# Segment maxima subtracted from PSUM by halves, rows weighed during the splitting, and half of the sum one-hots made by ScalarE

### What is the reference?

```python
e = jnp.einsum('ehd,hd->eh', act, att)
m = jax.ops.segment_max(e, dst, num_segments=n)
p = jnp.exp(e - m[dst])
denom = jax.ops.segment_sum(p, dst, num_segments=n)
alpha = p / (denom[dst] + 1e-16)
out = jax.ops.segment_sum(alpha[..., None] * xl[src], dst, num_segments=n)
```

### What was edited?

The maxima are subtracted from the scores straight out of PSUM, in two halves of two heads each, and ScalarE takes its exponentials in the same halves; the exponential of the negated maxima reads PSUM too. The clamp of the maxima at zero moves into the operation that joins the two scans. The flags of the segments' last edges are turned earlier and copied by ScalarE. VectorE weighs the first two pairs before the splitting and two more during it. ScalarE makes the one-hots of every odd pair, with an absolute distance and a rectified one minus it. TensorE starts the row sums of the first four pairs without the parts, and adds their parts behind them; in the loop the order within a pair is rows, rows, parts, parts instead of rows, parts, rows, parts. The semaphores' declarations are left out here.

```diff
@@ -220,6 +220,7 @@
         tile_no = ty[:, 400:400 + STEPS]
         chosen = ty[:, 600:600 + 2 * STEPS].rearrange("p (g s) -> p g s", g=2)
         wide_onehot = ty[:, 0:8 * BN].rearrange("p (s u n) -> p s u n", s=4, u=2)
+        sum_distance = msg[:, 1, 2 * ROW - 2 * BN:2 * ROW].rearrange("p (u n) -> p u n", u=2)
         inside = ty[:, 40:40 + STEPS]
         inside2 = ty[:, 40 + STEPS:40 + 2 * STEPS]
...
@@ -289,6 +292,12 @@
         def row_at(base, offset, size):
             return in_bytes(base)[:, bass.ds(offset, size * WORD)].bitcast(fp32)
+        def by_half(view):
+            return view.rearrange("p (q u) h -> p h u q", u=2)
+        def edge_max(n):
+            return bank[n][:, 0:2 * STEPS].rearrange("p (h u q) -> p h u q", h=2, u=2)
         sums_all = psum[0:BN, 0:5, :].rearrange("p a b -> p (a b)")
         parts_all = xr_all[:, STEPS * EXT:STEPS * EXT + STEPS * PARTS // 2]
@@ -570,18 +579,48 @@
                 act.wait_ge(pairs_ready, n + 1)
                 nc.scalar.activation(m_e[:, 2 * n:2 * n + 2, :], bank[n][0:PAIRS, :].rearrange("p (h e) -> p h e", h=2),
                                      ACT.Copy).then_inc(pairs_copied, 1)
-            act.wait_ge(exp_in, 1)
-            nc.scalar.activation(extras[:, :, 0:H], score[:, :, :], ACT.Exp).then_inc(exp_done, 1)
-            nc.scalar.activation(extras[:, :, H:2 * H], extras[:, :, H:2 * H], ACT.Exp, scale=-1.0).then_inc(exp_done, 1)
-            for n, ready in enumerate((exp_done, shifted)):
-                act.wait_ge(ready, 1)
-                nc.scalar.activation(parts[:, :, n * H:(n + 1) * H], extras[:, :, n * H:(n + 1) * H],
-                                     ACT.Copy).then_inc(parts_hi, 1)
+            act.wait_ge(max_ready, 1)
+            act.wait_ge(flags_turned, 1)
+            nc.scalar.activation(parts[:, :, 2 * H].rearrange("p (q u) -> p u q", u=2),
+                                 bank[2][:, 0:STEPS].rearrange("p (u q) -> p u q", u=2), ACT.Copy).then_inc(flags_ready, 1)
+            act.wait_ge(max_turned, 2)
+            for n in range(2):
+                act.wait_ge(exp_in, n + 1)
+                nc.scalar.activation(extras[:, :, 2 * n:2 * n + 2], score[:, :, 2 * n:2 * n + 2], ACT.Exp).then_inc(exp_done, 1)
+            for n in range(2):
+                nc.scalar.activation(by_half(extras[:, :, H + 2 * n:H + 2 * n + 2]), edge_max(n), ACT.Exp,
+                                     scale=-1.0).then_inc(last_done, 1)
+            act.wait_ge(exp_done, 2)
+            nc.scalar.activation(parts[:, :, 0:H], extras[:, :, 0:H], ACT.Copy).then_inc(parts_hi, 1)
+            act.wait_ge(shifted, 1)
+            nc.scalar.activation(parts[:, :, H:2 * H], extras[:, :, H:2 * H], ACT.Copy).then_inc(parts_hi, 1)
             for n in range(2):
                 act.wait_ge(parts_rest, n + 1)
                 nc.scalar.activation(parts[:, :, EXT + n * H:EXT + (n + 1) * H], rests[n], ACT.Copy).then_inc(parts_mid, 1)
+            def sum_onehots(i, g, k):
+                number = g if i is None else 4 * i + g
+                at = 2 * g * WORD
+                if k:
+                    act.wait_ge(sum_onehot, k if i is None else 2 * i + k)
+                for u in range(2):
+                    rel_one = row_at(rel_all, at + u * WORD if i is None else i * (8 * WORD) + at + u * WORD, 1)
+                    done = nc.scalar.activation(sum_distance[:, u, :], count_row[:, 0:BN], ACT.Abs, bias=rel_one, scale=-1.0)
+                done.then_inc(sum_apart, 1)
+                act.wait_ge(sum_apart, k + 1 if i is None else 2 * i + k + 1)
+                if i is not None or g >= 4:
+                    act.wait_ge(step_summed, number - 3)
+                nc.scalar.activation(wide_onehot[:, g % 4, :, :], sum_distance, ACT.Relu, bias=1.0,
+                                     scale=-1.0).then_inc(sum_onehot, 1)
+            sum_onehots(None, 1, 0)
+            sum_onehots(None, 3, 1)
+            with act.Fori(0, PAIRS // 4 - 1) as i:
+                sum_onehots(i, 5, 2)
+                sum_onehots(i, 7, 3)
+            sum_onehots(None, PAIRS - 2, 2 * (PAIRS // 4))
             def attended_out(b):
@@ -964,7 +1003,7 @@
             link(nc.vector.tensor_scalar(carry[:, 8:12], bank[5][0:PAIRS, 0:H], carry[:, 4:5], None, ALU.add))
             link(nc.vector.tensor_scalar(carry[:, 12:16], bank[5][0:PAIRS, H:2 * H], carry[:, 5:6], None, ALU.add))
-            link(nc.vector.tensor_tensor(m_fwd, m_fwd, m_bwd, ALU.max))
+            link(nc.vector.scalar_tensor_tensor(m_fwd, m_fwd, 0.0, m_bwd, ALU.max, ALU.max))
             for in_segment, first in ((first_segment, 8), (last_segment, 12)):
                 for h in range(H):
                     mark(nc.vector.scalar_tensor_tensor(m_fwd[:, h, :], in_segment, carry[:, first + h:first + h + 1],
@@ -972,36 +1011,17 @@
                 settle()
             nc.vector.memset(wait_taker[:, 1:2], 0.0).then_inc(max_ready, 1)
-            dve.wait_ge(max_turned, 1)
             for n in range(2):
-                for h in range(2):
-                    mark(nc.vector.tensor_scalar(
-                        extras[:, :, H + 2 * n + h].rearrange("p (q u) -> p u q", u=2),
-                        bank[n][:, h * STEPS:(h + 1) * STEPS].rearrange("p (u q) -> p u q", u=2), 0.0, None, ALU.max))
-            for flags in (extras, parts):
-                mark(nc.vector.tensor_copy(flags[:, :, 2 * H].rearrange("p (q u) -> p u q", u=2),
-                                           bank[2][:, 0:STEPS].rearrange("p (u q) -> p u q", u=2)))
-            settle()
-            nc.vector.tensor_tensor(score[:, :, :], score[:, :, :], extras[:, :, H:2 * H], ALU.subtract).then_inc(exp_in, 1)
-            dve.wait_ge(exp_done, 2)
-            nc.vector.tensor_tensor(extras[:, :, H:2 * H], extras[:, :, H:2 * H],
-                                    extras[:, :, 2 * H:EXT].broadcast_to([P, STEPS, H]), ALU.mult).then_inc(shifted, 1)
-            for n in range(2):
-                dve.wait_ge(parts_hi, n + 1)
-                nc.vector.tensor_tensor(rests[n], extras[:, :, n * H:(n + 1) * H], parts[:, :, n * H:(n + 1) * H],
-                                        ALU.subtract).then_inc(parts_rest, 1)
-            for n in range(2):
-                dve.wait_ge(parts_mid, n + 1)
-                nc.vector.tensor_tensor(parts[:, :, EXT + (2 + n) * H:EXT + (3 + n) * H], rests[n],
-                                        parts[:, :, EXT + n * H:EXT + (n + 1) * H], ALU.subtract).then_inc(parts_ready, 1)
+                dve.wait_ge(max_turned, n + 1)
+                nc.vector.tensor_tensor(by_half(score[:, :, 2 * n:2 * n + 2]), by_half(score[:, :, 2 * n:2 * n + 2]),
+                                        edge_max(n), ALU.subtract).then_inc(exp_in, 1)
             def weigh_source(i, g):
-                nc.vector.tensor_tensor(wide_onehot[:, g % 4, :, :], count_row[:, 0:BN].unsqueeze(1).broadcast_to([P, 2, BN]),
-                                        group_at(rel_all, i, g, 2).unsqueeze(2).broadcast_to([P, 2, BN]), ALU.is_equal)
+                if g % 2 == 0:
+                    nc.vector.tensor_tensor(wide_onehot[:, g % 4, :, :],
+                                            count_row[:, 0:BN].unsqueeze(1).broadcast_to([P, 2, BN]),
+                                            group_at(rel_all, i, g, 2).unsqueeze(2).broadcast_to([P, 2, BN]), ALU.is_equal)
                 def part(base, words):
                     at = g * 2 * words * WORD
@@ -1014,8 +1034,29 @@
                     part(ext_all, EXT).rearrange("p (u e) -> p u e", u=2)[:, :, 0:H].unsqueeze(3).broadcast_to([P, 2, H, D]),
                     ALU.mult).then_inc(weighted_ready, 1)
-            for g in range(4):
-                weigh_source(None, g)
+            def leave_rest(n):
+                dve.wait_ge(parts_hi, n + 1)
+                nc.vector.tensor_tensor(rests[n], extras[:, :, n * H:(n + 1) * H], parts[:, :, n * H:(n + 1) * H],
+                                        ALU.subtract).then_inc(parts_rest, 1)
+            def leave_last(n):
+                dve.wait_ge(parts_mid, n + 1)
+                nc.vector.tensor_tensor(parts[:, :, EXT + (2 + n) * H:EXT + (3 + n) * H], rests[n],
+                                        parts[:, :, EXT + n * H:EXT + (n + 1) * H], ALU.subtract).then_inc(parts_ready, 1)
+            dve.wait_ge(exp_done, 2)
+            weigh_source(None, 0)
+            weigh_source(None, 1)
+            dve.wait_ge(last_done, 2)
+            dve.wait_ge(flags_ready, 1)
+            nc.vector.tensor_tensor(extras[:, :, H:2 * H], extras[:, :, H:2 * H],
+                                    parts[:, :, 2 * H:EXT].broadcast_to([P, STEPS, H]), ALU.mult).then_inc(shifted, 1)
+            leave_rest(0)
+            leave_rest(1)
+            leave_last(0)
+            weigh_source(None, 2)
+            leave_last(1)
+            weigh_source(None, 3)
             with dve.Fori(0, PAIRS // 4 - 1) as i:
                 for g in range(4, 8):
```

(57 more changed lines are left out.)

### Where does the old version spend its time?

One profiled execution on the slowest core, in us unless ns is written; L12 is line 12 of the kernel. 1 busy time (PEld: TensorE's weight loads), 2 busy tenths in 40 slices (PEclk: granted clock), 3 DMA queues, 4 the chain that ended last, 5 costly groups with the idle time before them and its releaser, 6 DMA issues.

```text
span 654.7 us, 8364 instructions
## 1 busy us (share of the span) xinstructions
PE 550.3 (84%) x2264; PEld 383.1 (59%) x2265; DVE 527.1 (81%) x971; ACT 171.4 (26%) x407; POOL 185.3 (28%) x188
## 2 busy tenths in 40 slices
PE   1999687887787779984579999875789999999996
PEld 0788465666666667662268888633455555555552
DVE  4876859999988896555799999778999999999834
ACT  1011424444444454441200000012222222212210
POOL 0000577777777677771000000000000000000000
PEclk9999979999999999998579999976999999999999
DMA  9993435555555534441000059920001100111102
GB/s 242 237 238 86 122 102 150 156 159 155 150 153 144 136 103 123 108 108 31 0 0 0 0 130 248 268 75 1 0 0 32 32 22 10 32 32 32 31 31 64
DMA packets 33548, 61.28 MB, mean 94 GB/s; under 512 B 5103, under 2 KB 22124, under 8 KB 33522
## 3 DMA queue, kind: packets, MB, share of 16 engines
q1 hardware_dynamic: 25554, 38.85, 22.7%
q0 software_dynamic: 7968, 22.11, 12.6%
HBM read 50.20 MB, written 10.75 MB: 93 GB/s over the span
## 4 chain that ended last, share of the span: by engine, by line
PE 47%; POOL 25%; DVE 13%; issue 9%; DMA 4%; ACT 2%; SPq 1%; ACTq 0%; DVEq 0%; POOLq 0%
POOL arena L451 25%; PE psum L1361 14%; PE psum L1414 10%; PE psum L1434 8%; PE psum L1177 5%; PE psum L1394 4%; DMA arena<-xl_table,idx 3%; PE psum L1188 1%; PE psum L1403 1%; DVE arena L764 1%; DVE arena L765 1%; DVE arena L766 1%; DVE stats L1065 1%; DVE arena L756 1%; DVE q_max L753 1%
## 5 line engine op out<-in xcount | busy, mean ns | idle before, releaser
L451 POOL DMA_INDIRECT arena<-xl_table,idx x166 | 174.5, 1051 | 63.8 <-issue 50.3
L1256 PE MATMUL psum<-xr_all,onehotT 125*128 x332 | 93.2, 404 | 40.1 <-ACT onehotT L521 27.9
L1414 PE MATMUL psum<-arena 128*125 128x352 f32 x320 | 98.0, 465 | 0.8 <-ACT arena L604 0.8
L1361 PE MATMUL psum<-arena,scratch 128*125 (+1 forms) x332 | 92.1, 426 | 4.4 <-DVE arena L1012 4.4
L1256 PEld LDWEIGHTS psum<-xr_all,onehotT 125*128 125x128 f32 x332 | 57.3, 192 | 61.4 <-issue 54.2
L1262 PE MATMUL psum<-arena,slide 128*128 (+1 forms) x332 | 88.4, 386 | 1.4 <-DMA arena<-xl_table,idx 1.4
L459 POOL TENSOR_TENSOR r_y<-r_a,r_half 125x1 f32<-125x1 f32 x10 | 6.6, 658 | 290.8 <-DVE r_a L1070 290.8
L886 DVE SCALAR_TENSOR_TENSOR msg<-psum,att_row 128x512 f32<-128x512 f32 x83 | 56.3, 678 | 35.0 <-PE psum L1262 34.8
L1414 PEld LDWEIGHTS psum<-arena 128*125 128x125 f32 x320 | 60.8, 190 | 38.7 <-issue 6.8
L1262 PEld LDWEIGHTS psum<-arena,slide 128*128 128x128 f32 x332 | 63.3, 192 | 13.1 <-DMA arena<-xl_table,idx 2.6
L1361 PEld LDWEIGHTS psum<-arena,scratch 128*125 128x125 f32 x332 | 50.2, 192 | 18.6 <-issue 6.1
(11 more groups left out here) (222 smaller groups left out, 677.9 us busy)
## 6 DMA issues: line engine op xcount, KB each, us to landing
arena<-xT SPq DMA_DIRECT2D x5, 1000.0 KB, 18.3
arena<-x SPq DMA_DIRECT2D x5, 896.0 KB
arena<-x SPq DMA_DIRECT2D x1, 4480.0 KB
out<-arena SPq DMA_DIRECT2D x10, 448.0 KB
arena<-gu_table SPq DMA_DIRECT2D x1, 2816.0 KB, 38.1
arena<-xl_table,idx POOLq DMA_INDIRECT x166, 2.8
arena<-f_gu SPq DMA_DIRECT2D x5, 512.0 KB, 4.6
gu_table<-arena SPq DMA_DIRECT2D x5, 512.0 KB, 3.9
```

Source lines behind the costliest of these rows:

```text
L451: nc.gpsimd.indirect_dma_start(out=gathered[:, s, :], out_offset=None, in_=xl_table[:, :], in_offset=bass.IndirectOffsetOnAxis(ap=idx[:, s ...
L1256: mm(bank[2 + 2 * slot + u][:, 0:ROW], onehotT[:, slot, u, :], xr_all[0:BN, bass.ds(columns[u], ROW)], start=True, stop=False)
L1361: mm(sums_all[:, bass.ds(columns[u], HID)], wide_onehot[:, slot, u, :], part(arena[:, :], ROW)[:, 0:HID], start=False, stop=True, skip_gro ...
L1414: last = mm(bank[5 + half][0:BN, 0:INTER], xqT[:, k, :], gu_sb[:, k, half * INTER:(half + 1) * INTER], start=(k == 0), stop=(k == KC - 1))
```

### How fast was the old version?

| what | value |
|---|---|
| time, median of 3 runs | 656.47 us (656.33 to 657.33) |
| profiled execution, own time | 656.53 us |
| its span in the trace | 654.7 us |
| TensorE busy (PE) | 550.3 us, 84% of the span |
| VectorE busy (DVE) | 527.1 us, 81% |
| ScalarE busy (ACT) | 171.4 us, 26% |
| chain that ended last, share of TensorE | 47% |
| of that the row sums, L1361 | 14% of the span |
| L518 ACT, 125x256 absolute distance in the scoring stage | 472 ns |
| L521 ACT, 125x256 one-hot from it | 417 ns |

### What did the forecast say?

The prediction took TensorE to set the pace, busy 86.92 of 87.00 us in the loop before. Its sum was 656.47 - 4.4 (entry) - 0.7 (product order) = 651.4 us, range 648.6 to 653.4.

### Faster or slower?

| kernel | median of its runs | lowest to highest |
|---|---|---|
| before, beside these runs | 656.4 us | 656.05 to 657.33 |
| changed | 648.65 us | 647.95 to 651.17 |

What follows compares the result with a forecast made beforehand.

Steps and rivals of the forecast that it cites:

- Row sums start when the zero fills end, about 4.4 us earlier: Entry: with two pairs weighed before the splitting, row sums start as fills end, near 326.4 instead of 330.84 us.
- The split chain then has time; little or no stall: First four pairs: splitting into parts has the time of eight row products to finish, with little or no stall expected.
- The 4.2 us at clock 0.50 move along, neither shorter nor longer: Opening of the sums: the 4.2 us at granted clock 0.50 move with the earlier start, their length unchanged.
- The order rows, rows, parts, parts returns up to 0.05 us a pair; I count 0.7 us: Loop: one of two exposed loads per pair becomes bf16, 140 instead of 192 ns; up to 4 us, counted as 0.7.
- Moving every second one-hot to ScalarE is worth nothing: Loop: moving every second one-hot off VectorE frees an engine that does not set the pace; priced at nothing by itself.
- The forecast rival, ScalarE too slow: Loop: ScalarE's one-hots take 2.5 us against 2.2, losing 12 us, time about 664 us; slower by over 0.2% had 0.06.

### Why was the prediction right, and where its sum was off?

The main cause of the gain is that the segment sums start 4.71 us earlier behind the maxima, 8.10 instead of 12.81 us, since they now follow the zero fills without a wait for rows weighed behind the splits into parts; the second is the order of products in the loop, 1.99 us. Together with 0.29 us lost in the first four pairs, the changed stretch is 6.41 us shorter, of a measured 656.4 - 648.65 = 7.75 us. The other 1.34 us lie ahead of the stretch and behind it, where the change does next to nothing, and are within what these parts vary from one profiled execution to the next.

**Row sums start when the zero fills end, about 4.4 us earlier: right.** They start at 325.84 us, on the end of the fills, and came 4.71 us nearer to the maxima. Of the 0.3 us beyond the forecast 0.28 come from turning the flags of the segments' last edges earlier: in the kernel before that stood between the maxima and the fills,

```profile
319.31 0.49 PE L1340 MATMUL psum<-slide,seg_last 83*128 83x83 f32 x2
```

and the fills now begin 1.41 instead of 1.69 us behind the maxima. With the fp32 fills issued twice over, the start moved by 5.13 us, the length added. With the first pairs weighed behind the splitting again, TensorE waited 2.09 us for VectorE and the start moved by 2.17 us.

**The split chain then has time; little or no stall: right only with the halved subtraction, and half a step missing.** With one subtraction and one exponential over all heads put back, the start stayed at 8.10 us, but the second pair waited 2.32 us for ScalarE's one-hot and the first four pairs took 11.30 instead of 6.75 us. So the halves are worth 4.55 us beside the early weighing, 2.04 of them in TensorE's idle time and 2.51 in products at a lower clock, where the prediction gave them no price. What it missed is a stall behind the four pairs: 0.96 us, since all four slots now come free at once.

**The 4.2 us at clock 0.50 move along, neither shorter nor longer: wrong.** In the changed kernel the clock rose sooner, about 3.4 us behind the first row product instead of 4.3. Windows of the changed kernel, columns as above:

```profile
325.84:329.00 3.16, 3.16 (x9) 2.46 (x9) 2.65 (x5) 2.93 (x9) 0.00 (x0) 0.50 0.00 0
329.00:330.00 1.00, 1.00 (x6) 0.89 (x5) 0.00 (x0) 0.14 (x1) 0.00 (x0) 0.90 0.00 0
```

and of the kernel before, where the row products begin at 330.84:

```profile
335.00:336.00 1.00, 1.00 (x7) 0.84 (x6) 0.62 (x2) 0.00 (x0) 0.00 (x0) 0.91 0.00 0
```

TensorE was busy with the first four pairs for 5.79 us instead of 6.46, which pays 0.67 of the 0.96 us stall back; the stretch lost 0.29 us. From the pairs of the kernel before (2.12 us at clock 0.50, 1.08 at 1.00) an estimate gives 0.5 of the 0.67 us to the clock and the rest to the row products that now follow one another. No run ties the moment of the rise to one part of the change: in other runs with parts of it undone the clock rose 3.3 to 3.9 us behind the first row product, with the fills doubled 5.1 us, and with the undivided subtraction, where TensorE stood idle in between, 10.5 us. What sets it is open, and I count this part of the gain as luck.

**The order rows, rows, parts, parts returns up to 0.05 us a pair; I count 0.7 us: the mechanism right, the size off.** This is the term that was mis-sized. With the old order put back and all else changed, the loop took 85.67 us, as before the change (85.65), against 83.66. With the new order and all one-hots on VectorE it took 82.28 us. So the order is worth 3.4 us (85.65 - 82.28), 0.043 us for each of 79 pairs, close to the upper bound; 1.4 us of it are given back. The records agree with the way that was forecast: the second record of a row product starts 0.297 us behind the first where a parts product stands ahead of it and 0.216 us elsewhere, and the new order has one such place in a pair instead of two. That saves 0.08 us, of which 0.03 are lost behind the second parts product.

**Moving every second one-hot to ScalarE is worth nothing: wrong, it costs.** With VectorE making all one-hots the loop was 1.38 us shorter; VectorE's busy time then rose from 66.12 to 78.47 us of the loop and held TensorE up only once in the loop, for 0.41 us. The forecast rival, ScalarE too slow (651.4 and its 12 us make 663.4, not the 664 named), is not it: ScalarE and VectorE waited for TensorE to free slots, not the reverse, as the waits of the changed kernel show (engine, line, whom it waited for: us in total, times, longest).

```profile
ACT scratch L615 <- PE psum L1412: 35.7, 38, 2.3
DVE scratch L1022 <- PE psum L1412: 16.8, 37, 2.9
```

The cost is the wait that the second maker puts into TensorE's stream. With VectorE making all one-hots but TensorE still waiting for a second semaphore at every odd pair, the round of four pairs went back from 4.13 to 4.22 us on average and the loop to 84.18 us. Without the single early wait for VectorE (0.51 us there, 0.41 with the second wait gone, none in the changed kernel) the three loops take 83.67, 81.87 and 83.66 us: the second wait costs 1.80 us, ScalarE's work nothing.

The traces hold TensorE's register and branch instructions as well, which the views do not print, and they show how. The second wait adds two to the 24 of a round. In the changed kernel the first weight load of each of 18 rounds starts 0.05 us behind the end of the register instruction that waits for its rows: the instruction stream sets the round, at 4.22 us. Without the second wait the stream runs ahead of that load, by 0.05 us early in the loop and by 0.8 us late in it, and the products set the round, at 4.13 us. With the old order of products a round takes 4.33 us, more than the stream needs, and there the same wait cost nothing that shows (85.67 against 85.65 us).

In all, the entry came 0.3 us better than its term and the order 1.3 us better, the first four pairs lost 0.29 us that the sum had at nothing, and about 1.3 us came from outside the stretch, where it had no term. So the time ended at 648.65 us, 0.05 us inside the low edge of 648.6 to 653.4. The direction and the main cause were forecast; that the time fell just inside the range is luck.

### What carries over to other kernels?

Look for the engine that idles between two things that it could already do: here TensorE stood 4.36 us behind its fills, waiting for rows that VectorE weighed only behind the splits, though only the parts products need the splits. Weighing first, on a shorter way to the exponentials, and issuing the products that need less first took the wait away. Once the start hangs on something else (here the fills, which end 8.1 us behind the maxima), further shortening of the old chain does not move it, but it may still be needed by what follows, as the halved subtraction was. And do not move work off an engine that does not set the pace without counting what it adds to the one that does: a second maker means a second wait in that engine's instruction stream, and here, where that stream gained only some 0.06 us a round of four pairs on the products, the wait cost 0.1 us a round although the data was there.

### What did the runs show of the hardware?

The order of short and long products matters on TensorE. A pair with two row products (256 fp32 columns) and two parts products (25 bf16 columns) takes 1.082 us as rows, parts, rows, parts (85.65 / 79 is 1.084) and 1.032 us as rows, rows, parts, parts. Both have two loads behind a short product; in the second order one of these is the bf16 load, recorded at 138 instead of 191 ns. That the load's length makes the difference fits these numbers but is argued: the second order also changes between fp32 and bf16 products twice in a pair instead of four times, and no run separates the two. The Trainium skill says on the page "TensorE: Matmul & The Clock Gate", section "LDWEIGHTS (loading the stationary operand)", that a load takes as long as its columns, and gives a formula, with no type in it, by which 125 columns come to an estimated 104 ns. By that rule the exchange of one load for the other would bring nothing; the trace does not agree, with 191 and 138 ns recorded and 0.050 us a pair gained at a granted clock of 1.00.

TensorE's instruction stream can set its pace with the data there and the engine busy. At a granted clock of 1.00 a round of four pairs took 4.13 us with 24 register and branch instructions in its stream and 4.22 us with 26, and in the second case each round's first load started 0.05 us behind the register instruction ahead of it.

The granted clock stayed at 0.50, 1.2 GHz, while TensorE turned the maxima and filled banks from one row of zeros: through 8.10 us in the changed kernel and, with the fp32 fills doubled, through 13.23 us in which it was busy 13.12. It rose during the row products that came behind. The same page of the Trainium skill, in the section "Part 1: The HAM clock gate", says that the lower rate is the default and activity releases it; the rise in the row products agrees, and busy time alone, as the profile counts it, did not bring it here.
